# One block for both layers: part of the second layer's start moved into the first layer's slots

### What is the reference?

```python
h = jnp.maximum(_layernorm(x, axis=-1), 0.0)
x = x + _L0_gnn_ref(h, adj, ...)
h = jnp.maximum(_layernorm(x, axis=-1), 0.0)
x = x + _L1_gnn_ref(h, ..., adj)
...
# _L0_gnn_ref
h = jnp.einsum('bnd,ade->bane', feat_in, W)
th = jnp.tanh(h)
attn = attn_src + jnp.swapaxes(attn_dst, 2, 3)
attn = jnp.where(attn >= 0, attn, LEAKY_ALPHA * attn)
attn = jax.nn.softmax(jnp.where(mask, jnp.float32(-999.0), attn), axis=-1)
feat_out = jnp.einsum('banm,bame->bane', attn, h) + b
...
feat_out = jax.nn.elu(feat_out)
gate = jax.nn.sigmoid(feat_in @ H_w.T + H_b)
return gate * feat_out + (1.0 - gate) * feat_in
...
# _L1_gnn_ref
q = _heads(seq_inputs @ Wq + bq)
k = _heads(seq_inputs @ Wk + bk)
v = _heads(seq_inputs @ Wv + bv)
scores = jnp.einsum('bhqd,bhkd->bhqk', q, k) / np.sqrt(HEAD_SIZE)
probs = jax.nn.softmax(scores + bias, axis=-1)
ctx = jnp.einsum('bhqk,bhkd->bhqd', probs, v)
return ctx @ Wf + bf
```

### Which lines change?

Both phases now stand in one block, and the layer end, the first norm and the first transposes and projections are functions that both call. The layer end of batch 0 is cut into pieces in graph slots 2 to 10, that of batch 1 in slots 9 to 14, with its last addition between the phases. The norm of batch 0 stands in graph slot 14 and its transposes, its four q/k projections and the splitting of the four dense weights in graph slot 15, after the pairs of heads (a lead step of pair n is listed after that pair). The dense phase begins with the slot that attends batch 0. Before it, VectorE, ScalarE and GpSimd wait for the landing of the last raw store, TensorE for the last raw evacuation. Buffers of the dense phase are laid over those of the graph phase by address, and PSUM holds two banks more in the graph phase. The three biases of the dense layer come laid out by partition in one array, and the graph bias comes repeated for all heads.

```diff
+def graph_slots(slot):
+
     slot(None, Batch(0, 0), None, Batch(0, 1))
-    slot(Batch(0, 0), Batch(0, 1), None, Batch(0, 2))
-    last = NBATCH - 1
-    for c in range(1, last - 1):
-        slot(Batch(0, c), Batch(0, c + 1), Batch(0, c - 1), Batch(0, c + 2))
-    slot(Batch(0, last - 1), Batch(0, last), Batch(0, last - 2), None)
-    slot(Batch(0, last), None, Batch(0, last - 1), None)
-    slot(None, None, Batch(0, last), None)
+    for c in range(NBATCH):
+        att, front, ahead = (Batch(0, c + i) if c + i < NBATCH else None for i in range(3))
+        slot(att, front, Batch(0, c - 1) if c > 0 else None, ahead)
+    slot(None, None, Batch(0, NBATCH - 1), None)
+
+
+def dense_slots(slot):
+
+
+    for c in range(NBATCH + 1):
+        att, front, pre = (Batch(0, c + i) if c + i < NBATCH else None for i in range(3))
+        slot(att, front, Batch(0, c - 1) if c > 0 else None, pre)
 
...
+GATHER_AT = {3: ((FIRST, 0),), 4: ((FIRST, 1),), 5: ((FIRST, 2),), 6: ((FIRST, 3),),
+             10: ((SECOND, 0), (SECOND, 1)), 11: ((SECOND, 2), (SECOND, 3))}
+ELU_PARTS_AT = {4: ((FIRST, 0),), 5: ((FIRST, 1),), 6: ((FIRST, 2),), 7: ((FIRST, 3),),
+                11: ((SECOND, 0), (SECOND, 1)), 12: ((SECOND, 2), (SECOND, 3))}
+BLEND_AT = {7: ((FIRST, 0), (FIRST, 1)), 8: ((FIRST, 2), (FIRST, 3)),
+            13: ((SECOND, 0), (SECOND, 1)), 14: ((SECOND, 2), (SECOND, 3))}
...
+def load_parts(sp, le, parts, b):
+    sp.wait_ge(le.x1_done.sem, le.x1_done.done(b, 0))
+    sp.sem_inc(le.alone_sp, 1)
+    sp.dma_start(le.raw[:, :, :], parts["raw"][b.index, :, :, :]).then_inc(le.raw_in.sem, 16)
+    sp.dma_start(le.hmean[:, :], parts["hmean"][b.index, :, :].broadcast_to([P, D])).then_inc(le.hmean_in.sem, 16)
+    sp.dma_start(le.gate[:, :, :], parts["gate"][b.index, :, :, :]).then_inc(le.gate_in.sem, 16)
+    sp.dma_start(le.h0[:, :, :], parts["h0"][b.index, :, :, :]).then_inc(le.h0_in.sem, 16)
+
...
+def first_transpose(pe, le, k):
+    if k >= 2:
+        pe.wait_ge(le.hi_done.sem, le.hi_done.done(FIRST, k - 1))
+        pe.wait_ge(le.lo_done.sem, le.lo_done.done(FIRST, k - 1))
+    for t in range(NT):
+        pe.wait_ge(le.h1_done.sem, le.h1_done.done(FIRST, t + 1))
+        mm = pe.transpose(le.front_bank[k % 2][:, t * P:(t + 1) * P], le.h1[:, t, k * P:(k + 1) * P], le.ident[:, :])
+    mm.then_inc(le.hT_ready.sem, 1)
...
+def first_transposed_hi(act, le, k):
+    act.wait_ge(le.hT_ready.sem, le.hT_ready.done(FIRST, k + 1))
+    act.activation(le.hT_hi[:, k], le.front_bank[k % 2][:, :], ACT.Identity).then_inc(le.hi_done.sem, 1)
+
+
+def first_transposed_lo(dve, le, k):
+    dve.wait_ge(le.hi_done.sem, le.hi_done.done(FIRST, k + 1))
+    dve.tensor_tensor(le.hT_lo[:, k], le.front_bank[k % 2][:, :], le.hT_hi[:, k], ALU.subtract
+                      ).then_inc(le.lo_done.sem, 1)
+
+
+def first_qk(pe, le, n):
+    if n == 0:
+        pe.wait_ge(le.hi_done.sem, le.hi_done.done(FIRST, KT))
+        pe.wait_ge(le.lo_done.sem, le.lo_done.done(FIRST, KT))
+        pe.wait_ge(le.const_lo, 2)
+    if n >= 2:
+        pe.wait_ge(le.qk_hi.sem, le.qk_hi.done(FIRST, n - 1))
+        pe.wait_ge(le.qk_lo.sem, le.qk_lo.done(FIRST, n - 1))
+    g, i = n // 2, n % 2
+    cols = slice(g * P, (g + 1) * P)
+    for k in range(KT):
+        for m, (lhs, rhs) in enumerate(((le.w_hi[i], le.hT_hi), (le.w_hi[i], le.hT_lo), (le.w_lo[i], le.hT_hi))):
+            mm = pe.matmul(le.front_bank[(n + 1) % 2][:, :], lhs[:, k, cols], rhs[:, k],
+                           start=k == 0 and m == 0, stop=k == KT - 1 and m == 2)
+    mm.then_inc(le.qk_ready.sem, 1)
+
+
+def first_qk_hi(act, le, n):
+    g, i = n // 2, n % 2
+    if n == 0:
+        act.wait_ge(le.consts_in, 16 * 2)
+        act.wait_ge(le.const_lo, 2)
+    act.wait_ge(le.qk_ready.sem, le.qk_ready.done(FIRST, n + 1))
+    act.activation(le.s_hi[i][:, g], le.front_bank[(n + 1) % 2][:, :], ACT.Identity,
+                   bias=le.b_cols[:, i, g:g + 1]).then_inc(le.qk_hi.sem, 1)
+
+
+def first_qk_lo(dve, le, n):
+    g, i = n // 2, n % 2
+    dve.wait_ge(le.qk_hi.sem, le.qk_hi.done(FIRST, n + 1))
+    dve.scalar_tensor_tensor(out=(le.s_lo0, le.s_lo1)[i][:, g], in0=le.front_bank[(n + 1) % 2][:, :],
+                             scalar=le.b_cols[:, i, g:g + 1], in1=le.s_hi[i][:, g],
+                             op0=ALU.add, op1=ALU.subtract).then_inc(le.qk_lo.sem, 1)
+
...
+                if at == 8:
+                    load_x(sp, le, x, FIRST)
+                if at == 10:
+                    store_x1(sp, le, x1, FIRST)
+                if at == 13:
+                    load_x(sp, le, x, SECOND)
+                if at == LAST:
+                    load_weights_qk()
...
+                if at in (2, 9):
+                    pre = FIRST if at == 2 else SECOND
+                    stored_parts(pre)
+                    load_parts(sp, le, parts, pre)
+                if at == LAST:
+                    load_weights_vf()
+                    load_adj(sp, le, adj, FIRST)
+
+            slot(None, None, None, Batch(0, 0))
+            graph_slots(slot)
             for c in (NBATCH - 2, NBATCH - 1):
-                for t in (h0_out, raw_out):
...
+                if at == 2:
+                    pool.wait_ge(le.consts_in, 16 * 2)
+                    pool.tensor_scalar(le.bias1[:, :], le.bias1[:, :], 1.0, None, ALU.add).then_inc(le.bias_made, 1)
+                    pool.wait_ge(le.bias_made, 1)
+                if at in GATHER_AT:
+                    for b, t in GATHER_AT[at]:
+                        gather(pool, le, b, t)
+                if at in (6, 12):
+                    half_gate(pool, le, FIRST if at == 6 else SECOND)
+                if at in BLEND_AT:
+                    for b, t in BLEND_AT[at]:
+                        blend(pool, le, b, t)
+                if at == 9:
+                    add_guest(pool, le, FIRST)
+                if at == LAST - 1:
+                    norm_rstd(pool, le, FIRST)
+
+            graph_slots(slot)
...
+            def lead(at, pr):
+                if at in (3, 10) and pr == 0:
+                    for t in range(NT):
+                        lone_share(act, le, FIRST if at == 3 else SECOND, t)
+                if at in ELU_PARTS_AT and pr in (1, 3):
+                    for b, t in ELU_PARTS_AT[at][pr // 2:pr // 2 + 1]:
+                        exponential(act, le, b, t)
+                if (at, pr) == (LAST - 1, 4):
+                    norm_relu(act, le, FIRST)
+                if (at, pr) == (LAST, 0):
+                    weight_hi(act, le, 0)
+                    weight_hi(act, le, 1)
+                if (at, pr) == (LAST, 1):
+                    for k in range(KT):
+                        first_transposed_hi(act, le, k)
+                if at == LAST and pr >= 2:
+                    first_qk_hi(act, le, pr - 2)
+                if at == LAST and pr >= 4:
+                    weight_hi(act, le, pr - 2)
...
+            def lead(pr):
+                if pr == 1:
+                    for k in range(KT):
+                        first_transpose(pe, le, k)
+                if pr >= 2:
+                    first_qk(pe, le, pr - 2)
...
+            def lead(at, pr):
+                if at in ELU_PARTS_AT and pr in (3, 5):
+                    for b, t in ELU_PARTS_AT[at][pr // 4:pr // 4 + 1]:
+                        elu(dve, le, b, t)
+                if (at, pr) == (LAST - 1, 1):
+                    norm_stats(dve, le, FIRST)
+                if (at, pr) == (LAST - 1, 2):
+                    norm_shift(dve, le, FIRST)
+                if (at, pr) == (LAST, 1):
+                    weight_lo(dve, le, 0)
+                    weight_lo(dve, le, 1)
+                    for k in range(KT):
+                        first_transposed_lo(dve, le, k)
+                if at == LAST and pr >= 2:
+                    first_qk_lo(dve, le, pr - 2)
+                if (at, pr) == (LAST, 5):
+                    weight_lo(dve, le, 2)
+                    weight_lo(dve, le, 3)
...
-            for i, w in enumerate((w_q, w_k, w_v, w_f)):
-                sp.dma_start(stage[i], w.rearrange("(k p) n -> p k n", p=P)).then_inc(weights_in[i], 16)
-            for i, bias in enumerate((b_q, b_k, b_v)):
-                sp.dma_start(b_cols[:, i], bias.rearrange("(k p) -> p k", p=P),
-                             allow_slow_non_contiguous=True).then_inc(consts_in, 16)
-            sp.dma_start(bf_all[:, :], b_f.rearrange("(o n) -> o n", o=1).broadcast_to([P, D])
...
+            make_mask(FIRST)
+            add_guest(pool, le, SECOND)
+            pool.wait_ge(stored.raw_out.sem(END), stored.raw_out.done(END))
+            pool.wait_ge(bf_in, 16)
+            dense_slots(slot)
...
+            act.wait_ge(stored.raw_out.sem(END), stored.raw_out.done(END))
+            dense_slots(slot)
...
+            pe.wait_ge(stored.raw_done.sem, stored.raw_done.done(END, 2 * PAIRS))
+            dense_slots(slot)
...
```

(81 more changed lines are left out.)

489 lines of the change are left out of this document (264 added, 225 removed).

### What did one profiled run look like?

One profiled execution on the slowest core, in us unless ns is written; L12 is line 12 of the kernel. 1 busy time (PEld: TensorE's weight loads), 2 busy tenths in 40 slices (PEclk: granted clock), 3 DMA queues, 4 the chain that ended last, 5 costly groups with the idle time before them and its releaser, 6 DMA issues.

```text
span 1995.5 us, 30396 instructions
## 1 busy us (share of the span) xinstructions
PE 1796.5 (90%) x9744; PEld 1120.2 (56%) x9744; DVE 1418.3 (71%) x2877; ACT 1041.9 (52%) x2392; POOL 526.8 (26%) x477
## 2 busy tenths in 40 slices
PE   4999999999999999406999999999999999999996
PEld 3555555555555555104566666666666666666664
DVE  2888888888888887624667676766676667666653
ACT  4454454544544554205566655665566656665552
POOL 0000000000000000058255435553464346533100
PEclk9999999999999999857999999999999999999998
DMA  3333333333333334233313331334223422342011
GB/s 95 147 133 133 133 133 134 133 133 133 133 134 134 133 133 144 91 112 121 116 46 118 116 132 54 111 116 134 70 93 116 137 77 89 110 137 80 12 48 58
DMA packets 105618, 220.23 MB, mean 110 GB/s; under 512 B 12707, under 2 KB 74549, under 8 KB 105461
## 3 DMA queue, kind: packets, MB, share of 16 engines
q1 hardware_dynamic: 96148, 205.52, 29.9%
q10 hardware_dynamic: 9312, 12.79, 1.8%
HBM read 154.32 MB, written 63.95 MB: 109 GB/s over the span
## 4 chain that ended last, share of the span: by engine, by line
PE 34%; issue 7%; ACT 6%; DVE 5%; DMA 4%; POOL 2%; ACTq 1%; SPq 0%; DVEq 0%; POOLq 0%
PE a_ps_f L1263 12%; PE a_ps_p L1314 6%; PE a_ps_o L1327 6%; PE a_ps_s L1303 6%; PE a_ps_m L1263 3%; ACT a_prob L1196 2%; DVE a_raw L1465 2%; ACT a_h L1146 2%; DMA a_rdn_all<-rdn_rows_scratch 1%; DMA a_raw<-raw_scratch 1%; DVE a_prob L1422 1%; DMA a_hmean<-hmean_scratch 1%; ACTq L1172 1%; ACT a_guest L1208 1%; ACT a_s_hi L1160 1%
## 5 line engine op out<-in xcount | busy, mean ns | idle before, releaser
L770 DVE SCALAR_TENSOR_TENSOR g_prob<-g_g_all,g_qb,g_adjT 128x512 f32<-128x512 f32 x768 | 516.6, 743 | 114.1 <-PE g_ps_o L642 113.5
L642 PE MATMUL g_ps_o<-g_prob,g_h 128*33 128x512 f32 x1536 | 348.9, 595 | 0.0
L1196 ACT ACTIVATE a_prob<-a_prob,a_neg_max 128x512 f32<-128x512 f32 x384 | 273.5, 714 | 121.5 <-DVE a_neg_max L1422 121.5
L1422 DVE CUSTOM_DVE_ANT_0 a_prob<-a_ps_s,a_mask 128x512 f32<-128x512 f32 x384 | 249.0, 686 | 80.2 <-PE a_ps_s L1303 79.7
L1314 PE MATMUL a_ps_p<-a_ident,a_prob 128*128 128x128 f32 x1536 | 210.8, 280 | 13.6 <-ACT a_prob L1196 13.6
L1409 DVE SCALAR_TENSOR_TENSOR a_s_lo<-a_ps_f,a_b_cols,a_s_hi 128x512 fp32r<-128x512 f32 x96 | 72.1, 751 | 202.8 <-ACT a_s_hi L1160 164.6
L1314 PEld LDWEIGHTS a_ps_p<-a_ident,a_prob 128*128 128x128 f32 x1536 | 165.0, 141 | 86.7 <-issue 59.0
L379 POOL TENSOR_TENSOR g_rstd<-g_mv,g_minus_half 128x4 f32<-128x4 f32 x16 | 23.3, 1456 | 715.2 <-DVE g_mv L690 699.7
L1327 PE MATMUL a_ps_o<-a_probT,a_v 128*64 128x512 f32 x768 | 207.8, 620 | 0.5 <-DVE a_context L1447 0.5
L642 PEld LDWEIGHTS g_ps_o<-g_prob,g_h 128*33 128x33 f32 x1536 | 82.3, 110 | 197.2 <-issue 167.9
L1202 ACT ACTIVATE a_probT<-a_ps_p 128x512 f32<-128x512 f32 x192 | 114.1, 594 | 138.8 <-PE a_ps_p L1314 138.4
(11 more groups left out here) (147 smaller groups left out, 3742.5 us busy)
## 6 DMA issues: line engine op xcount, KB each, us to landing
g_g_all<-g_rows_scratch SPq DMA_DIRECT2D x96, 512.0 KB, 5.4
raw_scratch<-g_raw SPq DMA_DIRECT2D x16, 794.0 KB, 5.0
a_raw<-raw_scratch SPq DMA_DIRECT2D x16, 794.0 KB, 7.2
g_xin<-x SPq DMA_DIRECT2D x16, 768.0 KB, 7.5
h_scratch<-g_h SPq DMA_DIRECT2D x16, 768.0 KB, 3.3
gate_scratch<-g_gate SPq DMA_DIRECT2D x16, 768.0 KB, 7.4
a_gate<-gate_scratch SPq DMA_DIRECT2D x16, 768.0 KB, 8.8
a_h<-h_scratch SPq DMA_DIRECT2D x16, 768.0 KB, 9.4
```

The lines of the kernel that those rows point to most:

```text
L642: pe.matmul(ps_o[pr % 2][64 * a:64 * a + GE + 1, :], h2[att.parity][:, m, h], prob[:, n % 8], start=m == 0, stop=m == NT - 1).then_inc(pro ...
L770: dve.scalar_tensor_tensor(out=prob[:, n % 8], in0=g_all[:, g_slot(b, pr) + a], scalar=qb[p][:, m, h:h + 1], in1=adjT[p][:, m], op0=ALU.ma ...
L1196: act.activation(tile, tile, ACT.Exp, bias=neg_max[:, h, t:t + 1], scale=-1.0, accum_out=den[:, h, t:t + 1]).then_inc(exp_done.sem, 1)
L1422: dve.tensor_tensor_reduce(out=prob[:, prob_slot(b, g, t, a)], in0=ps_s[a][:, :], in1=mask[b.parity][:, t], scale=-1.0 / AE ** 0.5, scalar ...
```

### What were the times without the change?

| what | value |
|---|---|
| median of three runs | 1997.96 us |
| the profiled execution's own time | 1998.84 us |
| its span in the trace | 1995.5 us |
| PE busy (TensorE, matmuls) | 1796.5 us, 90% |
| DVE busy (VectorE) | 1418.3 us, 71% |
| ACT busy (ScalarE) | 1041.9 us, 52% |
| POOL busy (GpSimd) | 526.8 us, 26% |
| store of raw, issue to landing | 5.0 us |
| load of raw, issue to landing, median | 7.2 us |

### What happened to the run time?

Faster: a run takes 3.0% less time than it did.

The changed kernel takes 1937.3 us (median of four runs, 1936.56 to 1941.65) against 1997.85 us before. The ratio is 0.9703, with a 95% interval of 0.969 to 0.9717: 60.5 us less.

The account below looks back on a forecast made before the run. No throughput bound was seen where the change acts, only a chain between the phases: 100 us less 8 left and 37 returning in graph slots gives 55, less 3 is 52 us saved, 1946 us, range 1930 to 1962.

Parts of the forecast that it names:

- The gap closes, 100 less 8 us: Between last raw store and first score step: 100.0 us shrink to 8, 5.0 for the store's landing, rest waits and restart.
- The last graph slot grows by some 33 us, mostly by latency: Last slot, VectorE full: projections 22 us (5.5 each), transposes with splits about 6, weight splits 2.7 mid-slot and 2.7 late.
- Norm statistics and ELU pieces put 4 us on the path of slots 2 to 14: Some 11 us of VectorE work in slots with VectorE about 15% free; 4 us of it on the path.
- the feared case: Slots 2 to 15: lead steps wait across engines, 8 us in each of 14, about 2018 us; slower by over 0.2%: 0.03.
- 3 us for collisions and a fallen clock: Taken off the 55 us gain for small collisions and a clock that may have fallen at the restart: 3 us.
- The sum: Whole kernel: 100 less 8 less 37 gives 55 us, less 3 gives 52 us less, 1946 us.

### Why was the prediction right?

**The main cause.** In the kernel before, 100.0 us lay between the last raw store and the first score step of the second phase, filled with a chain: constants and loads, the layer end of batch 0, its norm, its transposes and projections. The change took the layer ends off that chain by running them beside graph slots that TensorE bounds. That is the largest part: with the projections listed behind the slots in both, the kernel took 1979.7 us with both layer ends put back between the phases and 1925.5 us with them in the slots, 54.2 us apart. One part of the chain needed no move at all: with only the bias arrays laid out, the kernel before took 1978.3 us instead of 1997.8. Over the interleaving of the projections into the last graph slot the change loses: there it paid 31.2 us for work that takes 22.7 us by itself and covers a store's landing, and with the projections listed after the slots the kernel is 11.8 us faster than as changed.

**The gap closes, 100 less 8 us.** Right, and it closed further: 3.7 us are left, 3.50 of them the landing of the last raw store. The forecast took 5.0 us for the landing and 3 for waits and restart; the landing was shorter and the rest did not show, since TensorE began its scores before the store was issued.

**The last graph slot grows by some 33 us, mostly by latency.** The forecast put this together from 22 us for four projections (5.5 each), 6 for the transposes and 5.4 for the weight splits; the slot grew by 31.2. The mechanism was right, and the close total is in part luck. A pair of heads took 11.3 to 11.6 us where VectorE's own work on it is 5.3, so the projections cost 24.4 us, some 6 each, of which 5.3 to 5.6 were standing. The transposes cost 4.7. The splits cost only 2.2 of their 5.2 us, as VectorE stood 2.97 us for the last evacuation in the kernel before, and the splits that stand late fill that. That VectorE stands behind TensorE and ScalarE there, and that this and not the work sets the cost, was shown by moving three subtractions one pair later: 1924.0 us, 13.3 us less with the same instructions.

**Norm statistics and ELU pieces put 4 us on the path of slots 2 to 14.** Too much: 1.1 us up to slot 14's raw store, of which 0.6 stand there at slot 0's raw store already, before the first moved step (110.89 against 110.25). VectorE was busier, but the slots are TensorE's (99.7 of 105 us busy in the window from 145 to 250), and from slot 0's raw store to slot 13's they follow each other every 49.27 us before and every 49.31 us after. So the feared case, that a moved step holds up its engine in every slot by some 8 us, did not come.

**3 us for collisions and a fallen clock.** About right in size, but not for the clock. The clock did fall for the values product (0.57 granted from 860 to 864), which cost 1.4 us at most for nine matmuls 0.32 instead of 0.17 us apart, and VectorE stood for the store then anyway. But from the first score step to the first output the kernel now takes 3.7 us longer, with a mean granted clock of 0.96 in both kernels. ScalarE scales the mean row of batch 2 there between its exponentials, and that row's load was issued 1.9 us before the first score step in the kernel before (925.88 against 927.82) and is issued 2.6 us after it now (866.49 against 863.88), because it is listed behind the store of batch 1's rows, and GpSimd has these rows ready only at 865.4, as it makes the mask for the first scores before them. ScalarE idled 3.02 us ahead of that scaling, which came 9.7 us after the first score step instead of 6.2. No run changed this alone, but the traces of the other runs go the same way: with the load issued 1.1 us before the first score step (two blocks, biases laid out) the stretch takes 120.4 us, with 2.6 us after it (subtractions one pair later) 123.5, with 4.3 us after it (projections behind the slots) 125.3 and with 5.3 us after it (layer ends behind the slots too, reordered) 127.3.

**The sum.** 52 us less were forecast, 1946 us, and 60.5 us less came, 1937.3 us. The terms that were too careful are the gap (8 against 3.7), the slots (4 against 1.1) and the last slot (33 against 31.2), 9 us together, which is what lies between 1946 and 1937. The slots' term was the one furthest off in proportion, and the gap's the furthest off in us. The mechanism held, with the gap closed, the layer ends nearly free in the slots and the last slot long by standing; what it said nothing of is next.

**What the prediction did not see** is that 18 of the 100 us were no work of the chain but GpSimd's wait for one bias, and the sum took them as part of one gap. Laying out the bias arrays in the kernel before takes them away without any move: 19.5 us less, a third of the measured gain. That does not make a third of the gain the biases' own. Had the bias loads been left as they were, the changed kernel would need that bias first in graph slot 2, far from the gap, so the move may hide the wait as well; that kernel was not run. Taken in the order of the runs, the biases bring 19.5 us, the single block nothing that is clear of noise (1978.3 us against 1979.7), the layer ends in the slots 54.2, and the projections in the last slot cost 11.8: together 60.5.

What stays open: what the single block is worth by itself. With layer ends, splits, transposes and projections listed between the phases in one block the kernel took 1979.7 us, with two blocks and laid-out biases 1978.3 us, but the order of the steps differs between these two, and the one block loads weights and biases earlier. So what the 4.2 us from the last store to the first instruction of the second block (827.82 to 832.05) are worth can't be told from it.

### What carries over to other kernels?

When two phases meet, write down the chain from the last store of one to the first bound step of the other and move the part of it that is latency on idle engines (here the layer ends on GpSimd, ScalarE and VectorE, 54 us) under slots that another engine bounds. Work that needs the bounding engine of its slot gains nothing there: in the last slot, where VectorE was full, the projections took as long at best (1924.0 us for the kernel) as behind it (1925.5). If a chain across three engines has to go into a loop, list each engine's step one turn after the step it needs: a subtraction right behind its product cost 5.3 us of standing per turn, one turn later 0.9. And look at the small loads first: with the biases read in small pieces, the first step on a 794 KB load came 18 us later.

### What did the runs show of the hardware?

A load in small pieces can hold up large loads issued behind it. With the biases laid out, 2593 of 12707 transfers under 512 B are gone (10114 are left) and no bytes. The graph bias, which had been cut into runs of 32 floats, 128 B, landed 23.7 us after its issue in the kernel before and 7.8 us when laid out, and the 794 KB load issued behind it 25.1 and 9.2 us after its own. In between the DMA engines were not full but nearly idle: busy for 0.05 of the time at 10 GB/s from 842 to 860, against 0.89 and 366 GB/s from 860 to 866, when the large loads came through. The dense biases in transfers of 4 B did not do this (6.1 to 6.9 us to landing). The Trainium skill, DMA: Bandwidth & Descriptors, section "Why small descriptors are slow (HBM only)", says that each packet and descriptor has a cost of its own beside its bytes. The trace agrees in direction only: engines busy for 0.05 of the time are not held by such a cost alone, and what spaced the pieces no run here shows.

A VectorE step with two tensors from SBUF takes longer beside a GpSimd step, and so does the GpSimd step. The changed kernel's probability steps in slots 2 and 3 (minimum, median and maximum of one in ns), then those of the kernel before in the same stretch:

```profile
L1174 DVE SCALAR_TENSOR_TENSOR g_prob<-g_g_all,g_qb,g_adjT x90: 730/746/1499, 199.8 to 289.5; 128x512 f32<-128x512 f32 x90
```

```profile
L770 DVE SCALAR_TENSOR_TENSOR g_prob<-g_g_all,g_qb,g_adjT x91: 729/744/753, 199.7 to 290.0; 128x512 f32<-128x512 f32 x91
```

The median stays and the longest is twice as long. Where GpSimd's steps fall beside them, five such steps take 5.49 us where five of the median take 3.7, and GpSimd's own step with a_bias takes 1.33 us, where it took 0.99 us beside an idle VectorE (with the layer ends behind the slots, at 835.36):

```profile
249.02 5.49 DVE L1174 SCALAR_TENSOR_TENSOR g_prob<-g_g_all,g_qb,g_adjT 128x512 f32<-128x512 f32 x5
249.88 1.33 POOL L251 TENSOR_TENSOR a_raw<-a_raw,a_bias 128x384 f32<-128x384 f32 x1
251.29 1.34 POOL L254 TENSOR_TENSOR a_raw<-a_raw,a_guest 128x384 f32<-128x384 f32 x1
```

From 145 to 700 us the mean of one is 793 ns with the layer ends in the slots and 744 ns where they were taken out again. The Trainium skill, SBUF — State Buffer, section "SBUF: two separate sides", describes an exclusive lock on a shared port pair, held for a whole instruction; a step that takes twice its time while the others keep theirs is what such a lock gives, and the trace agrees. Here it cost next to nothing, as TensorE bounds those slots; in a kernel that VectorE bounds, with as much GpSimd work beside it, I estimate from these two means that it would be some 7% of these steps.
